# Router logits as 16-bit products over 128 rows, and the output-weight product ahead of both key halves

## The diff under test

The router hidden is made twice, in rows 0 to 63 and again in rows 64 to 127 (the first-layer router weights, its bias and the second-layer weights are laid out twice by the host). ScalarE makes a 16-bit copy `rh` of all 128 rows, and VectorE overwrites rows 64 to 127 of it with the low part, so one product over 128 rows holds high and low part; it is made twice, against the high and the low part of the second weights. In the batch, `kvo_product(b)` comes ahead of both key halves on TensorE, its parts ahead of the key parts on ScalarE and VectorE, and VectorE makes `kxT_lo` ahead of the statistics.

```diff
--- before.py
+++ after.py
@@ -102,7 +102,7 @@
         xT = sb(pa, "normed_T", [P, 2, 2, 2, SEQ], f16)
         xn = sb(pa, "normed", [P, TB, C], f32)
         xhl = sb(pa, "normed_parts", [P, 2, TB, 2, C], f16)
-        rr = sb(pa, "router_hidden", [HID, SEQ], f32)
+        rr = sb(pa, "router_hidden", [P, SEQ], f32)
         qr = sb(pa, "q_relu", [P, 2, SEQ], f32)
         qs = sb(pa, "q_parts", [P, 2, 2, SEQ], f16)
         kr = sb(pa, "k_relu", [P, 2, 2 * C], f32)
@@ -110,10 +110,9 @@
         Wvo = sb(pa, "v_out_weights", [P, 2, 2, C], f16)
         kxT = sb(pa, "kx_parts", [P, 2, 2, C], f16)
         kvo = sb(pa, "kv_out_parts", [P, 2, 2, C + 4], f16)
-        Wrf = sb(pa, "router_w1_f32", [P, 2, HID], f32)
-        Wr = sb(pa, "router_w1", [P, 2, 2, HID], f16)
-        wr2s = sb(pa, "router_w2", [HID, E], f32)
-        br1s = sb(pa, "router_b1", [HID, 1], f32)
+        Wrf = sb(pa, "router_w1_f32", [P, 2, 2 * HID], f32)
+        wr2s = sb(pa, "router_w2", [P, E], f32)
+        br1s = sb(pa, "router_b1", [P, 1], f32)
         even = sb(pa, "k_sum_scale", [P, 1], f16)
         st = sb(pa, "bn_stats", [P, 2, TB, 6], f32)
         mv = sb(pa, "mean_var_steps", [P, 5, TB], f32)
@@ -186,6 +185,8 @@
         posf, pint, pos_i = carve([NG, 2], f32), carve([2, NG * 2], i32), carve([NG * 2], i32)
         before, ones = carve([P], f16), carve([P], f16)
         ranks = carve([NG + 1, E], f32)
+        rh, Wr2 = carve([SEQ], f16), carve([2, E], f16)
+        Wr = carve([4, 2 * HID], f16).rearrange("p (a c) h -> p a c h", a=2)
         assert at[0] <= (NCH - SCR) * 2 * CHUNK
         ta = tm[:, 0:NG * E].rearrange("p (g e) -> p g e", e=E)
         cmp_m = tm.rearrange("p (k e m) -> p k e m", e=E, m=16)
@@ -217,6 +218,7 @@
         stats_d, aggr_d, var_d, sd_d = sem("bn_stats_done"), sem("mean_var_step"), sem("var_done"), sem("std_done")
         nw_d, xn_d, xhi_d, xlo_d = sem("newton_step"), sem("normed_done"), sem("normed_hi_done"), sem("normed_lo_done")
         tr_d, xth_d, xtl_d = sem("transposed"), sem("xT_hi_done"), sem("xT_lo_done")
+        w2r_hi, w2r_lo, r_hi, r_lo = sem("router_weight2_hi"), sem("router_weight2_lo"), sem("router_hidden_hi"), sem("router_hidden_lo")
         hid_d, r_d, lg_ps, lg_d = sem("router_hidden_done"), sem("router_relu_done"), sem("logits_product"), sem("logits_done")
         q_ps, qr_d, q_hi, q_lo = sem("q_product"), sem("q_relu_done"), sem("q_hi_done"), sem("q_lo_done")
         kv_ps, kr_d, kv_hi, kv_lo = sem("kv_product"), sem("k_relu_done"), sem("kv_hi_done"), sem("kv_lo_done")
@@ -612,7 +614,10 @@
 
             def router(b):
                 act.wait_ge(hid_d, b + 1)
-                A(rr[:, :], bank[N_B][0:HID, :], ACT.Relu, bias=br1s[:, 0:1], scale=1.0 / (S_X * S_W)).then_inc(r_d, 1)
+                A(rr[:, :], bank[N_B][:, :], ACT.Relu, bias=br1s[:, 0:1], scale=1.0 / (S_X * S_W)).then_inc(r_d, 1)
+                act.wait_ge(r_d, b + 1)
+                act.wait_ge(lg_ps, b)
+                A(rh, rr[:, :], ACT.Copy, scale=S_H).then_inc(r_hi, 1)
 
             def xT_lo(b, q):
                 act.wait_ge(tr_d, b * 2 + 2)
@@ -660,8 +665,8 @@
                 kxT_hi(b)
                 router(b + 1)
                 std(b + 2, q)
+                kvo_hi(b)
                 k_part(b + 1, 0)
-                kvo_hi(b)
                 k_part(b + 1, 1)
                 x_hi(b + 2, q, g + 1)
                 chunk(b, 0)
@@ -684,6 +689,7 @@
             xT_lo(0, 0)
             split_hi(1, 0, Wa[:, 1, 0, :])
             act.wait_ge(small_in, 64)
+            A(Wr2[:, 0, :], wr2s[:, :], ACT.Copy, scale=S_W).then_inc(w2r_hi, 1)
             router(0)
             std(1, 1)
             k_part(0, 0, first=True)
@@ -875,8 +881,15 @@
 
             def logits(b):
                 dve.wait_ge(lg_ps, b + 1)
-                V.tensor_tensor(L[:, ds(b * TB, TB), :], bank[N_B][:, 0:TB * E].rearrange("p (t e) -> p t e", e=E),
-                                br2s.rearrange("p (a e) -> p a e", a=1).to_broadcast([P, TB, E]), ALU.add).then_inc(lg_d, 1)
+                V.scalar_tensor_tensor(out=L[:, ds(b * TB, TB), :], in0=bank[N_B][:, 0:TB * E].rearrange("p (t e) -> p t e", e=E),
+                                       scalar=1.0 / (S_H * S_W), in1=br2s.rearrange("p (a e) -> p a e", a=1).to_broadcast([P, TB, E]),
+                                       op0=ALU.mult, op1=ALU.add).then_inc(lg_d, 1)
+
+            def router_lo(b):
+
+                dve.wait_ge(r_hi, b + 1)
+                V.scalar_tensor_tensor(out=rh[HID:P, :], in0=rr[HID:P, :], scalar=S_H, in1=rh[HID:P, :],
+                                       op0=ALU.mult, op1=ALU.subtract).then_inc(r_lo, 1)
 
             def q_part(b, h):
                 dve.wait_ge(q_hi, b * 2 + h + 1)
@@ -926,12 +939,13 @@
                                            in1=xo[:, q, t * C:(t + 1) * C], op0=ALU.mult, op1=ALU.add).then_inc(n_d, 1)
 
             def batch(b, q, g):
+                kxT_lo(b)
                 stats(b + 2, q, g + 1)
-                kxT_lo(b)
                 variance(b + 2, q)
                 scale(b + 2, q)
+                router_lo(b + 1)
+                kvo_lo(b)
                 k_part(b + 1, 0)
-                kvo_lo(b)
                 norm(b + 2, q)
                 k_part(b + 1, 1)
                 logits(b + 1)
@@ -975,6 +989,10 @@
             split_lo(1, 1, Wa[:, 1, 0, :], Wa[:, 1, 1, :])
             variance(1, 1)
             scale(1, 1)
+            dve.wait_ge(w2r_hi, 1)
+            V.scalar_tensor_tensor(out=Wr2[:, 1, :], in0=wr2s[:, :], scalar=S_W, in1=Wr2[:, 0, :],
+                                   op0=ALU.mult, op1=ALU.subtract).then_inc(w2r_lo, 1)
+            router_lo(0)
             norm(1, 1)
             k_part(0, 0)
             logits(0)
@@ -1330,13 +1349,15 @@
                 pe.wait_ge(xth_d, b + 1)
                 pe.wait_ge(xtl_d, b + 1)
                 for n, (c, a, m) in enumerate(cam):
-                    ins = mm(bank[N_B][0:HID, :], Wr[:, a, c, :], xT[:, q, m, c, :], start=(n == 0), stop=(n == 5))
+                    ins = mm(bank[N_B][:, :], Wr[:, a, c, :], xT[:, q, m, c, :], start=(n == 0), stop=(n == 5))
                 ins.then_inc(hid_d, 1)
 
             def router_logits(b):
-                pe.wait_ge(r_d, b + 1)
+                pe.wait_ge(r_lo, b + 1)
                 for t in range(TB):
-                    ins = mm(bank[N_B][:, t * E:(t + 1) * E], rr[:, t * P:(t + 1) * P], wr2s[:, :], start=True, stop=True)
+                    for m in range(2):
+                        ins = mm(bank[N_B][:, t * E:(t + 1) * E], rh[:, t * P:(t + 1) * P], Wr2[:, m, :],
+                                 start=(m == 0), stop=(m == 1))
                 ins.then_inc(lg_ps, 1)
 
             def q_product(b, q, halves=(0, 1)):
@@ -1398,9 +1419,8 @@
             def batch(b, q, norm_ahead):
                 kxT_product(b, q)
                 router_hidden(b + 1, 1 - q)
-                k_product(b + 1, 1 - q, (0,))
                 kvo_product(b)
-                k_product(b + 1, 1 - q, (1,))
+                k_product(b + 1, 1 - q)
                 router_logits(b + 1)
                 num_product(b, True)
                 if norm_ahead:
@@ -1433,14 +1453,15 @@
             pe.wait_ge(wr_lo, 1)
             pe.wait_ge(xth_d, 1)
             for n, (c, a) in enumerate((c, a) for c in range(2) for a in range(2)):
-                mm(bank[N_B][0:HID, :], Wr[:, a, c, :], xT[:, 0, 0, c, :], start=(n == 0), stop=False)
+                mm(bank[N_B][:, :], Wr[:, a, c, :], xT[:, 0, 0, c, :], start=(n == 0), stop=False)
             pe.wait_ge(xtl_d, 1)
             for c in range(2):
-                ins = mm(bank[N_B][0:HID, :], Wr[:, 0, c, :], xT[:, 0, 1, c, :], start=False, stop=(c == 1))
+                ins = mm(bank[N_B][:, :], Wr[:, 0, c, :], xT[:, 0, 1, c, :], start=False, stop=(c == 1))
             ins.then_inc(hid_d, 1)
             keep_warm(16)
             pe.wait_ge(w_lo, 2)
             k_product(0, 0, (0,))
+            pe.wait_ge(w2r_lo, 1)
             router_logits(0)
             k_product(0, 0, (1,))
             v_out_product()
@@ -1624,9 +1645,9 @@
         "x": a["L0_attn_x"].reshape(ROWS, C),
         "wts": np.concatenate([w1, w2], 1).reshape(NCH, P, CHUNK),
         "wa": np.concatenate([a["L0_attn_W_qkv"][:2 * C].T, a["L0_attn_W_qkv"][2 * C:], a["L0_attn_W_out"].T], 1).reshape(2, P, CHUNK),
-        "wr": a["L0_ffn_Wr1"].reshape(2, P, HID).transpose(1, 0, 2),
-        "br1": a["L0_ffn_br1"].reshape(HID, 1),
-        "wr2": a["L0_ffn_Wr2"],
+        "wr": np.tile(a["L0_ffn_Wr1"].reshape(2, P, HID).transpose(1, 0, 2), (1, 1, 2)),
+        "br1": np.tile(a["L0_ffn_br1"].reshape(HID, 1), (2, 1)),
+        "wr2": np.tile(a["L0_ffn_Wr2"], (2, 1)),
         "br2": a["L0_ffn_br2"].reshape(1, E),
         "b1": b1.reshape((E + 1) * 8, P).T,
         "b2": np.concatenate([a["L0_ffn_bs2"][None], a["L0_ffn_be2"]]).reshape(1, (E + 1) * C),
```

## The program it belongs to

```python
def _L0_attn_ref(x, W_qkv, W_out, b_out):
    qkv = jnp.einsum('bnd,ed->bne', x, W_qkv)
    q, k, v = jnp.split(qkv, 3, axis=-1)
    q = jax.nn.relu(q) + EPS
    k = jax.nn.relu(k) + EPS
    kv = jnp.einsum('bnd,bne->bde', k, v)
    z = 1.0 / (jnp.einsum('bnd,bd->bn', q, k.sum(axis=1)) + EPS)
    attn = jnp.einsum('bnd,bde,bn->bne', q, kv, z)
    return jnp.einsum('bne,fe->bnf', attn, W_out) + b_out

def _L0_ffn_ref(x, Wr1, br1, Wr2, br2, Ws1, bs1, Ws2, bs2, We1, be1, We2, be2):
    xf = x.reshape(-1, 256)
    logits = jax.nn.relu(xf @ Wr1 + br1) @ Wr2 + br2          # (4096, 64) @ (64, 8)
    gates = jax.nn.softmax(logits, axis=-1)
    tg, ti = jax.lax.top_k(gates, 2)
    tg = jax.nn.softmax(tg / 2, axis=-1)
    out = jax.nn.silu(xf @ Ws1 + bs1) @ Ws2 + bs2
    for e in range(8):
        h = jax.nn.silu(xf @ We1[e] + be1[e]) @ We2[e] + be2[e]
        out = out + jnp.sum(tg * (ti == e), axis=-1)[:, None] * h
    return out.reshape(x.shape)

xn = _layernorm(x, axis=-1)                                    # x: 8 x 512 x 256
x = x + _L0_attn_ref(xn, ...) + _L0_ffn_ref(xn, ...)
```

## Baseline

| quantity | value |
|---|---|
| time, median of 3 runs | 700.79 us (700.76 to 701.43) |
| the profiled execution's own time | 702.07 us |
| its span, first to last instruction | 700.2 us |
| granted TensorE clock | 0.998 of full speed |
| busy TensorE, VectorE, ScalarE, GpSimd | 98%, 52%, 57%, 32% |
| chain that ended last, by engine | PE 91%, DVE 5%, ACT 2% |

### Its profile

How to read it: one execution, slowest core, us unless ns; L and a number is a source line. 1 busy time by engine, 2 the same in 40 slices (tenths; PEclk the granted TensorE clock), 3 DMA queues, 4 the chain that set the end, 5 groups by cost and what they waited for, 6 DMA issues and landing times.

```text
span 700.2 us, 19808 instructions
## 1 busy us (share of the span) xinstructions
PE 686.5 (98%) x6436; PEld 598.1 (85%) x6437; DVE 364.7 (52%) x728; ACT 396.0 (57%) x823; POOL 220.6 (32%) x327
## 2 busy tenths in 40 slices
PE   6999999999999999999999999999999999999997
PEld 5777777788888888888888888888888888888886
DVE  6788888798987433333333323323323322237666
ACT  4677777686867545545545545545645634555542
POOL 4000001111114254454454454445444444121110
PEclk9999999999999999999999999999999999999999
DMA  7566766863754823233232223223223122338764
GB/s 238 190 211 209 240 234 225 261 194 125 244 180 156 198 76 77 68 80 78 67 79 78 69 77 80 69 76 80 70 75 83 47 62 70 103 130 287 233 192 176
DMA packets 75351, 96.09 MB, mean 137 GB/s; under 512 B 43952, under 2 KB 52272, under 8 KB 75184
## 3 DMA queue, kind: packets, MB, share of 16 engines
q1 hardware_dynamic: 61056, 49.28, 23.6%
q0 software_dynamic: 14256, 46.28, 21.5%
HBM read 58.04 MB, written 28.18 MB: 123 GB/s over the span
## 4 chain that ended last, share of the span: by engine, by line
PE 91%; DVE 5%; ACT 2%; issue 1%; DMA 1%; DVEq 0%; SPq 0%; ACTq 0%
PE bank L1501 36%; PE bank L1465 34%; PE bank L1476 3%; PE bank L1394 3%; PE bank L1353 3%; PE bank L1371 3%; PE bank L1345 3%; PE bank L1333 1%; PE bank L1383 1%; PE bank L1339 1%; PE bank L1325 1%; DVE weight_stage L1262 1%; DMA expert_weights<-in_x 1%; DVE hidden_parts L1113 1%; ACT hidden L726 0%
## 5 line engine op out<-in xcount | busy, mean ns | idle before, releaser
L1501 PE MATMUL bank<-expert_weights,hidden_parts 128*128 (+1 forms) x2472 | 278.8, 273 | 0.1
L726 ACT ACTIVATE hidden<-bank,b_columns 128x256 f32<-128x256 f32 x384 | 160.7, 473 | 200.5 <-PE bank L1465 200.3
L1501 PEld LDWEIGHTS bank<-expert_weights,hidden_parts 128*128 128x128 f16 x2472 | 240.7, 98 | 29.2
L1465 PE MATMUL bank<-tile_rows_T,expert_weights 128*128 128x256 f16 x2304 | 259.4, 273 | 0.0
L1465 PEld LDWEIGHTS bank<-tile_rows_T,expert_weights 128*128 (+1 forms) x2304 | 225.2, 98 | 26.3
L1113 DVE SCALAR_TENSOR_TENSOR hidden_parts<-hidden,hidden_parts 128x512 f16<-128x512 f32 x192 | 127.6, 689 | 167.3 <-ACT hidden_parts L731 167.2
L731 ACT ACTIVATE hidden_parts<-hidden 128x512 f16<-128x512 f32 x192 | 116.0, 633 | 0.0
L533 POOL DMA_INDIRECT expert_out_scratch<-y_rows,scatter_rows x64 | 71.5, 1116 | 53.7 <-POOL scatter_rows L529 53.7
L517 POOL DMA_INDIRECT tile_rows<-rows_scratch,gather_rows x64 | 66.3, 1037 | 39.8 <-POOL gather_rows L512 24.5
L1135 DVE SCALAR_TENSOR_TENSOR y_rows<-bank,b_rows 128x512 f32<-128x512 f32 x32 | 22.1, 691 | 82.8 <-PE bank L1501 80.3
L529 POOL COPY scatter_rows<-list_places 128x1 int32 (+1 forms) x64 | 13.3, 207 | 84.5 <-DMA expert_out_scratch<-y_rows,scatter_rows 42.9
(11 more groups left out here) (186 smaller groups left out, 573.4 us busy)
## 6 DMA issues: line engine op xcount, KB each, us to landing
weight_stage<-in_wts POOLq DMA_DIRECT2D x25, 512.0 KB, 4.9
expert_weights<-in_x SPq DMA_DIRECT2D x15, 512.0 KB, 5.6
rows_scratch<-normed_parts SPq DMA_DIRECT2D x8, 512.0 KB, 2.9
rows_T_scratch<-normed_T SPq DMA_DIRECT2D x8, 512.0 KB, 6.6
base_scratch<-expert_weights SPq DMA_DIRECT2D x8, 512.0 KB, 4.1
tile_rows_T<-rows_T_scratch SPq DMA_DIRECT2D x16, 256.0 KB, 3.9
weight_stage<-base_scratch SPq DMA_DIRECT2D x16, 256.0 KB, 3.3
expert_rows<-expert_out_scratch POOLq DMA_DIRECT2D x8, 512.0 KB, 6.1
```

The costliest lines, as they stand in the source:

```text
L726: ins = A(hb[:, k, i * TILE:(i + 1) * TILE], bank[UP_B[k]][:, i * TILE:(i + 1) * TILE], ACT.Silu, bias=b1s[:, ds(eb + (2 * k + i), 1)], sc ...
L1465: ins = mm(bank[UP_B[k]][:, i * TILE:(i + 1) * TILE], Wt[:, ds(e4 + c, 1), a, col:col + P].rearrange("p a n -> p (a n)"), xt[:, q, 2 * m + ...
L1501: ins = mm(bank[Y_B[q]][:, h * C:(h + 1) * C], hs[:, q, a, i, h * P:(h + 1) * P], Wt[:, ds(e4 + (2 + i // 4), 1), m, i % 4 * C:(i % 4 + 1) ...
```

## On the chip

Change in run time: +0.74%.

| | before | after |
|---|---|---|
| time, median | 700.79 us | 706.50 us (705.87 to 706.64, 4 runs) |
| ratio | | 1.0074 (1.0062 to 1.0087) |
| span of the profiled execution | 700.2 us | 704.0 us |
| that execution's own time | 702.07 us | 705.87 us |

The change makes the kernel 5.7 us slower. The profiled execution of before had a slow opening: this execution took 1.3 us more than the median, and the granted TensorE clock was 0.83 from 8 to 12 us and 0.74 from 12 to 16 us, where that of after shows 1.00. So the two traces are compared from the first kx product (keys by rows, line 1371 before, 1392 after) onwards: 25.37 us before and 24.77 us after. From there to the end it is 700.2 - 25.4 = 674.8 us before and 704.0 - 24.8 = 679.2 us after, 4.4 us more. The other 1.3 us of the medians' difference are put down to the opening; they are a difference, not read from a row.

The account below looks back on a forecast made before the run. A loop through VectorE, lengthened to 16.3 us, was taken to set the pace: six batches times 0.5 gave 3 us, last batch and opening about cancelling, so 700.8 + 3 = 703.8; predicted 703.6 us, range 699.8 to 705.8.

Parts of the forecast that it names:

- The direction: Whole kernel: slower, chance 0.71, because TensorE is hardly ahead of a loop through VectorE, which gets longer and sets the pace.
- six batches: Attention batches paced by the loop through VectorE: six times 0.5 us, so 3 us slower.
- last batch and all behind it: Last attention batch norms nothing ahead and gains 0.7 us; the experts behind it pass the shift on.
- opening: Before the batches: the logits now wait for VectorE, losing about as much as the 0.7 us the last batch gains.
- The loop's new length: Loop through VectorE in the attention batches: 15.5 us becomes 16.3 us, against batches of 15.8 us before.
- The term for the low half: New low half of the router hidden, a 512-column VectorE operation inside the loop: its like took 0.69 us.
- the 0.1 us for making the kx low parts ahead of the statistics: VectorE in the loop: the statistics must now also wait for ScalarE's kx parts, about 0.1 us.
- The base of the sum: Loop before the change: 9.0 us from kx parts to low normed parts plus 6.5 us back, 15.5 us in all.
- A step that held: TensorE in the batch: moving the product through the output weights ahead of the key halves costs nothing, its parts being ready.

## Review

### Why the prediction had the direction right and the size wrong

The main cause of the 5.7 us: after the change, in six attention batches, a loop that runs through VectorE sets the pace, not TensorE, and the change made this loop longer while it made TensorE's work shorter. The loop goes from ScalarE's kx parts (the high 16-bit part of the product of keys and rows) over VectorE's statistics, variance and norm of the rows two batches on to the low 16-bit part of the normed rows, and back over TensorE's transposes, query product and the next product of keys and rows. The mean batch went from 15.78 to 16.51 us, and from the first to the seventh of these products the traces show 94.57 us before and 99.16 us after, 4.6 us of the loss. With VectorE's low half of the router hidden left out in those batches (TensorE waiting for ScalarE's copy instead), a batch took 15.83 us, and the stretch from the first kx product to the end was 4.0 us shorter. With TensorE's wait for the read logits taken away instead, a batch stayed at 16.51 us and the time at 706.59 us. So TensorE's new waits are signs of the loop, and only the loop's length counts.

**The direction held.** The prediction said that TensorE was hardly ahead of this loop and that 0.7 us fewer passes in each batch would not count. The passes did shrink, from 1.05 to 0.36 us. TensorE is now idle for 7.8 us of a stretch of 96 us in which it was idle for 0.15.

**Where the 2.7 us are that the forecast lacks.** All three terms of the sum came out worse. The opening is what the medians' difference leaves.

| stretch | forecast | measured |
|---|---|---|
| six batches | +3.0 us | +4.6 us |
| last batch and all behind it | -0.7 us | -0.2 us |
| opening | +0.7 us | about +1.3 us |
| whole kernel | +3.0 us | +5.7 us |

**The loop's new length was priced too low; this is the step that failed.** The prediction made it 15.5 + 0.69 + 0.1 = 16.3 us, 0.5 us above the 15.8 us of before. It is 16.51 us. The term for the low half was right: 0.72 us from its start to the next operation, and 0.68 us a batch when it was left out. The mis-sized term is the 0.1 us for making the kx low parts ahead of the statistics: it is 0.5 us. With the 16-bit logits in the old order the variance steps began 1.60 us behind the end of ScalarE's kx parts and a batch took 16.02 us; in the new order it is 2.07 us and 16.51 us. In the old order the statistics started 0.31 us before that end and filled VectorE's wait for ScalarE. In the new order VectorE sits idle in it, and the statistics are followed at once by the step that needs them (from their start to the variance steps 1.43 us, where the next independent operation could start after 1.31 us).

**The base of the sum was too long, by luck in the other direction.** The 15.5 us were read in a kernel whose pace TensorE set. There the statistics started between 0.12 us before and 0.16 us behind the end of the kx parts in the last five of the six batches, and not 0.31 us before it, as they do when the loop sets the pace. An estimate of the loop's own length in the old order, without the low half, is 16.02 - 0.7 = 15.3 us. The sum is then 15.3 + 0.7 + 0.5 = 16.5 us. So the forecast of 16.3 has one term 0.4 us too small and one 0.2 us too large. Even and odd batches of before also differ: from the end of the kx parts to the low normed parts it took 9.43 us in one (91.74 to 101.17) and 9.01 in the next, and in the kernel after 10.09 and 9.93. Why they alternate was not followed further.

**The two parts of the change do not add up, and the prediction did not see it.** The new order alone made a batch 16.03 us long and the kernel 702.58 us; the 16-bit logits alone 16.02 us and 703.24 us. That is 0.25 and 0.24 us a batch, and together they cost 0.73. The estimate of 15.3 us says why: before, the loop alone would have been nearly 0.5 us shorter than the batch of 15.78 us. (Its steps did not stand that early: the weight loads of the transposes waited for the low parts in two of the six batches, 0.5 us together.) The low half alone, 0.7 us, uses up this slack, and only what is left of it makes the batch longer. The order alone, 0.5 us, would just use it up, but VectorE then also waits 0.25 us for the key parts, which ScalarE makes later (1.52 us from the low kvo parts to the norm, against 1.27 in after, where the low half fills that wait). Both together use up the slack once. The slack is worked out from the runs; no run took the wait for the key parts away.

**The last batch gained less.** It norms nothing ahead, and the prediction gave it 0.7 us. From its start (119.94 before, 123.93 after) to the next kx product it went from 14.77 to 14.46 us, 0.3 us less: TensorE waits 0.59 us for the logits to be read, behind which the numerator's last quarter stands. With the old order and the 16-bit logits the same stretch took 14.04 us, the full 0.7 us less.

**The opening lost more.** The prediction gave it about 0.7 us, as much as the last batch gained. The medians leave about 1.3 us to it. TensorE waits 1.54 us for the low half of the first router hidden; with these logits moved behind both key halves the first kx product came 0.71 us earlier (the kernel took 705.43 us, a difference within the noise of the times). The rest was not settled. The opening differs between executions by over 2 us. ScalarE split the router weights, twice as many as before, at 8.1 us in the profile of after; in the one where the loop's low half was left out it did so at 9.35 us, behind a wait for their DMA, and four router products behind it took 1.91 us instead of 1.02.

**A step that held.** The prediction said that moving the product through the output weights ahead costs TensorE nothing. Its weight load waits 0.21 us for its parts in each batch, but the product starts 1.29 us behind the router product, no later than the product that stood there in the old order (1.29 us with the 16-bit logits).

The weights of the router product became wider, 128 columns instead of 64, and this cost nothing: six loads took 1.00 us before and 0.98 us after, and from the first of the six products to the product behind them it was 1.41 us before and 1.29 us after. The Trainium skill, "TensorE: Matmul & The Clock Gate", section "Weight-path perf modes — Fast Weight Load (FWL) and DoubleRow", says that the fast load is used for 128 weights in a type other than FP32. The trace agrees as far as durations can tell: one load of 64 f16 columns took 110 ns, of 128 f16 columns 96 ns, and of 128 f32 columns (64 rows deep) 188 ns, each the median.

### What to carry to other kernels

Where one engine is nearly 100% busy in a pipelined stage, look for the second loop before a saving on the busy engine is booked: here a loop of about 15.3 us (an estimate) stood behind a batch of 15.78 us. In the six batches the 0.7 us saved on TensorE was worth nothing; in the last batch, which norms nothing ahead, it was worth 0.7 us in the old order. A loop's own length is not read from a kernel that another engine paces: there its steps stand where the slack lets them. Read it from a run in which the loop sets the pace, and price a new order between two such runs. Adding an operation to that loop cost its whole duration (0.68 us for one of 0.69), less the slack, which is there only once. An operation that waits for nothing belongs ahead of one that waits for another engine, as the statistics did; and a wait of the busy engine that can be taken away without effect, as 0.43 us a batch here, tells that its cause is elsewhere.

### What the runs showed of the hardware

VectorE's operation on 64 partitions by 512 columns took 0.69 us, the same as those on 128 by 512: half the partitions save nothing. Behind it, on rows 64 to 127, the next operation started 0.72 us after its start; behind operations of 512 columns on all 128 rows the next one started after 0.60 to 0.61 us where it waited for nothing. No run shows which difference between them makes this.

The four f32 logit products of 8 columns, 64 rows deep, came as eight records of about 0.12 us from one to the next (0.99 us in all). The eight 16-bit ones of 8 columns, 128 rows deep, follow each other after about 0.025 us (0.2 us in all before the next product could start).
